# A Mamba-2 and gated-FFN layer on one core: last convolution taps shared between three engines, a causal mask by rectifier and triangle, and other orders up to the segments

## The chip, the cores and the metric

The kernel runs on one core of one Trainium2 chip. The metric is the device time of one execution in microseconds (us), the median of several runs. Five engines work side by side, each through its own list of instructions in the order written: PE (TensorE, matrix products and transposes), DVE (VectorE), ACT (ScalarE), POOL (GpSimd) and SP (which here only issues transfers). They are tied to each other by semaphores alone.

## The reference

Two sequences of 512 tokens, 256 channels. A gated feed-forward block, a Mamba-2 block, and the same feed-forward block again. Only the Mamba-2 block is touched by the change:

```python
zxbcdt = u @ in_proj_kernel
xBC = silu(causal_conv1d(xBC, conv1d_weight))       # 768 channels, 4 taps
dt = softplus(dt + dt_bias);  dA = dt * -exp(A_log)
Lmat = exp(segsum(dA))       # exp(cs[i] - cs[j]) for i >= j, 0 above the diagonal
Y_diag = einsum('bclgn,bcsgn,bgrcls,bcsgrp->bclgrp', C, B, Lmat, x * dt)
...                          # states handed from chunk to chunk give Y_off
y = (Y_diag + Y_off + x * D) * silu(z)
y = y * rsqrt(mean(y * y) + EPS) * norm_weight
return y @ out_proj_kernel
```

## The kernel before

The 1,024 tokens are 8 tiles of 128 (tiles 0 to 3 are the first sequence, 4 to 7 the second), and a chunk of the state recurrence is one such tile. Every engine's list is written out by hand at the end of its block: a row of calls of small helpers, `convolve(9)`, `state_weights()`, `sum_rows()` and so on. Within an engine that list is the order; between engines a helper waits on counting semaphores. The pieces that matter here:

- **Convolution.** Twelve pieces n = 0 to 11 (two sequences by six channel tiles of 128). PE projects piece n into one of three PSUM banks (`project`, L1087). ACT makes the first tap of it with its bias and puts it into one of three buffers `cv` (`tap0`, L665). DVE adds the other three taps, each a read of the bank and of `cv` (`convolve`, L1769). ACT puts silu of it into `xc` (`silu`, L683). `project(n)` waits until the taps of piece n-3 are done, `tap0(n)` until `silu(n-3)` is done. Between these calls PE makes the gate z (`gate_z`, L1100), which ACT passes through silu (`silu_z`, L694).
- **Sums and decays.** DVE prepares dt (`dt_start`, `dt_end`), ACT does the softplus and the exponentials (`softplus_exp`, `softplus_ln`, `decays`), each with a load of another table of functions. PE turns the cumulated sums (`turn_sums`), ACT rounds them into `cs_hi` (`split_sums`, L711), and DVE makes rows of them (`sum_rows`, L1785 to L1793). POOL spreads these into `seg_mov` and `seg_stat`.
- **Segments.** For each tile p in the order 3, 0, 7, 1, 2, 4, 5, 6, PE's `segments(p)` puts cs[i] - cs[j] for 8 heads into two banks (`seg_ps`, L1149) and adds to it a matrix `below` that is 0 on and under the diagonal and about -1e30 above (L1151). ACT's `exp_seg(p)` (L706) takes the exponential of all 1,024 columns into `E(p)`. PE's `b_by_c(p)` (L1168) makes B times C of the tile in bank 1, and DVE's `weights(p)` (L1836) multiplies `E(p)` by it. `within_chunk(p)` (L1182) is the product that takes the result. DVE's `chunk_sum` (L1893) and `gated_u` (L1900), ACT's `square` and `evac_u` (L736, L717), PE's `turn_u` and `project_out` (L1190, L1198) and DVE's `residual` (L1843) follow.
- **States.** PE turns x and B (`turn_x`, `turn_B`, L1128), which ACT and DVE carry out of PSUM (`evac_x`, L700; `evac_B`, L1799). DVE weights x (`weighted_x`, L1812), PE makes the new state (`new_state`, L1135), DVE advances it (`decayed_state`, `advance`), and `from_state` (L1175) and `state_part` (L1880) take it to the output. Bank 1 is handed on from `evac_x(5)` to `b_by_c(0)`.
- **The second thought.** The last token of each sequence (tiles 3 and 7) goes through a chain of four small FFN steps on PE, DVE, ACT and POOL (`thought_in` to `repeat_thought`, L920 to L1550). Everything after it needs its result. `weights(5)`, `weights(6)` and `weights(7)` stand on DVE between pieces of that chain.

```python
def segments(p):
    ...
    for j in range(2):
        pe.matmul(bank[2 + j], seg_stat[:, i, :], seg_mov[:, g, 4 * j:4 * (j + 1), :], start=True, stop=False)
    for j in range(2):
        last = pe.matmul(bank[2 + j], ident_b[:, :], below[:, :].unsqueeze(1).to_broadcast([P, 4, P]), start=False, stop=True)
```

## Time and profile before

| what | value |
|---|---|
| runs before: median (lowest to highest of 3) | 196.5 us (195.66 to 196.79) |
| the profiled execution's own time | 195.15 us |
| its span, first to last instruction | 193.4 us |
| PE, busy | 162.8 us (84%) |
| DVE, busy | 162.5 us (84%) |
| ACT, busy | 90.7 us (47%) |
| POOL, busy | 86.5 us (45%) |
| mean granted TensorE clock | 0.985 |

The span is what the trace shows; the profiled execution's own time is 1.75 us longer. No engine is busy all the time, so the shares over the whole span say little: the program runs through stages with different limits, and the stage has to be looked at where something is changed.

### The profile page before, as it was taken

What the parts mean: (1) busy time and instruction counts of PE and PEld (TensorE: products, weight loads), DVE (VectorE), ACT (ScalarE), POOL (GpSimd) and SP (SyncE); (2) the same over time, 40 slices, a digit from 0 to 9 for tenths busy, and PEclk for the clock granted to TensorE, in tenths of its full rate; (3) what the DMA queues carried; (4) which work ended last, traced back from release to release, by engine and by line L of the source; (5) the groups of instructions that cost most, each with busy time, mean ns of one, the idle gap of its engine ahead of it and who ended that gap; (6) DMA issues with size and microseconds to landing.
All of it is one profiled execution on the core that took longest, in us unless ns stands there. A gap on an engine that the chain in (4) does not pass through costs nothing. (4 is left out here: it accounts for less than half of the span.)

```text
span 193.4 us, 4338 instructions
## 1 busy us (share of the span) xinstructions
PE 162.8 (84%) x1570; PEld 130.8 (68%) x1570; DVE 162.5 (84%) x495; ACT 90.7 (47%) x158; POOL 86.5 (45%) x109
## 2 busy tenths in 40 slices
PE   2798547998978998999687999999999999999710
PEld 2798546887536876867444568795879899988600
DVE  1689888798989999899998797867799888738995
ACT  3664354444163685999958543622253212314310
POOL 4103042496281300000489999653644263437580
PEclk9999999999999999999999999999999999999985
DMA  4997600000000000000000000000000000000013
GB/s 127 360 277 249 250 3 3 3 0 2 0 0 0 5 0 0 0 0 3 2 0 2 0 0 3 0 0 0 3 2 3 3 3 2 3 2 27 31 54 108
DMA packets 6769, 7.41 MB, mean 38 GB/s; under 512 B 1590, under 2 KB 6236, under 8 KB 6748
## 3 DMA queue, kind: packets, MB, share of 16 engines
q1 hardware_dynamic: 6452, 6.08, 9.6%
q10 hardware_dynamic: 296, 1.05, 1.7%
q8 instruction: 13, 0.21, 0.5%
q14 instruction: 8, 0.07, 0.1%
HBM read 6.08 MB, written 1.05 MB: 37 GB/s over the span
## 5 line engine op out<-in xcount | busy, mean ns | idle before, releaser
L393 POOL TENSOR_TENSOR rstd<-ve,mhalf 128x2 f32<-128x2 f32 (+1 forms) x24 | 16.8, 702 | 23.0 <-DVE ve L1384 17.9
L1769 DVE SCALAR_TENSOR_TENSOR cv<-seg_ps,conv_w,cv 128x511 f32<-128x511 f32 (+2 forms) x24 | 17.7, 746 | 0.6
L393 POOL TENSOR_TENSOR rs<-vs,mhalf 128x2 f32<-128x2 f32 x9 | 7.3, 813 | 24.1 <-DVE vs L1500 20.1
L434 POOL TENSOR_TENSOR seg_mov<-cs_rows,head_of_row 128x1024 fp32r<-128x1024 f32 x2 | 3.8, 1898 | 27.4 <-DVE cs_rows L1793 27.4
L1198 PE MATMUL bank<-w_out,cv 128*128 128x256 f32 x64 | 15.4, 384 | 0.0
L1007 PE MATMUL bank<-Hh,w_d 128*128 128x24 bf16 x384 | 11.2, 177 | 4.6 <-DVE Hh L1536 4.5
L1007 PEld LDWEIGHTS bank<-Hh,w_d 128*128 128x128 bf16 x384 | 10.4, 99 | 6.5 <-DVE Hh L1536 6.3
L980 PE MATMUL bank<-T,w_d 128*128 128x24 bf16 (+1 forms) x384 | 11.4, 178 | 2.0 <-DVE T L1484 2.0
L1087 PE MATMUL seg_ps<-xnT,w_in 128*128 128x512 f32 x48 | 12.8, 404 | 0.3 <-DVE cv L1769 0.3
L1100 PE MATMUL bank<-w_in,xnT 128*128 128x512 f32 x48 | 12.6, 402 | 0.0
L1198 PEld LDWEIGHTS bank<-w_out,cv 128*128 128x128 f32 x64 | 11.5, 190 | 1.5 <-ACT cv L717 0.3
L980 PEld LDWEIGHTS bank<-T,w_d 128*128 128x128 bf16 x384 | 10.9, 100 | 2.3 <-DVE T L1484 2.3
L736 ACT ACTIVATE cv<-yd 128x512 f32<-128x512 f32 x8 | 5.0, 630 | 14.8 <-DVE yd L1900 14.7
L470 POOL TENSOR_TENSOR xc<-xc,yo 128x512 f32<-128x512 f32 x6 | 8.2, 1365 | 7.5 <-DVE yo L1880 7.5
L1087 PEld LDWEIGHTS seg_ps<-xnT,w_in 128*128 128x128 f32 x48 | 8.6, 188 | 2.8 <-DVE cv L1769 1.1
L1100 PEld LDWEIGHTS bank<-w_in,xnT 128*128 128x128 f32 x48 | 8.7, 188 | 1.8
L446 POOL TENSOR_TENSOR xt<-xt,dt 128x512 f32<-128x512 f32 x8 | 9.2, 1155 | 0.6
L452 POOL TENSOR_TENSOR xc<-xt,head_par 128x512 f32<-128x512 f32 x8 | 9.2, 1154 | 0.0
L1769 DVE SCALAR_TENSOR_TENSOR cv<-bank,conv_w,cv 128x511 f32<-128x511 f32 (+2 forms) x12 | 9.0, 746 | 0.3
L1556 DVE SCALAR_TENSOR_TENSOR sz<-sz,bank 128x256 f32<-128x256 f32 x16 | 6.4, 413 | 2.7 <-PE bank L1023 1.7
L1219 PE MATMUL seg_ps<-w_gate,xnT 128*128 128x256 f32 x32 | 8.4, 385 | 0.1
L393 POOL TENSOR_TENSOR sr<-se,mhalf 128x1 f32<-128x1 f32 x8 | 4.9, 616 | 7.6 <-DVE se L1905 7.6
(243 smaller groups left out, 481.8 us busy)
## 6 DMA issues: line engine op xcount, KB each, us to landing
E_Sd<-in_L_attn_in_proj_kernel SPq DMA_DIRECT2D x1, 1288.0 KB, 9.3
xc<-in_L_ffn_d_w ACTq DMA_DIRECT2D x2, 512.0 KB, 4.2
xc<-in_L_ffn_d_w SPq DMA_DIRECT2D x2, 512.0 KB, 5.4
x<-in_L_attn_u SPq DMA_DIRECT2D x2, 512.0 KB, 7.6
result<-x SPq DMA_DIRECT2D x8, 128.0 KB, 1.7
w_out<-n_L_attn_out_proj_kernel SPq DMA_DIRECT2D x1, 512.0 KB, 10.1
w_agg<-in_L_ffn_agg_w SPq DMA_DIRECT2D x1, 256.0 KB, 5.1
w_gate<-in_L_ffn_gate_w SPq DMA_DIRECT2D x1, 256.0 KB
```

Of the source, the lines that this page charges most:

```text
L393: return pool.tensor_tensor(dst, src, mhalf[:, 0:1].to_broadcast([P, n]), ALU.pow)
L446: return pool.tensor_tensor(dst.rearrange("p (h q) -> p h q", h=NH), src.rearrange("p (h q) -> p h q", h=NH), w.unsqueeze(2).to_broadcast( ...
L452: pool.tensor_tensor(by_channel_head(x_by_D(i)), xt[:, i, :].rearrange("p (t a q) -> p t a q", t=XT, q=HD), head_par[:, 2, :].rearrange("p ...
L470: pool.tensor_tensor(x_by_D(ORDER[p]), x_by_D(ORDER[p]), yo[:, offs(p) % 2, :].rearrange("p (t n) -> p t n", t=XT), ALU.add).then_inc(xo_d ...
L980: last = pe.matmul(bank[4][:, m * UW:m * UW + COPIES * width * NB], w_d1[:, c, t, m * P:(m + 1) * P], copies(T_high[:, t, 0:width, :]), st ...
L1007: last = pe.matmul(bank[5][:, AT_DOWN + m * DW:AT_DOWN + (m + 1) * DW], w_d2[:, c, t, m * P:(m + 1) * P], copies(H_high[:, t, :, :]), star ...
L1087: last = pe.matmul(bank[(2, 3, 4)[n % 3]], w_in[:, w, t, DI + ct * P:DI + (ct + 1) * P], xnT[:, x, t, b * L:(b + 1) * L], start=(t == 0 an ...
L1100: last = pe.matmul(bank[6 + n % 2], xnT[:, x, t, i * P:(i + 1) * P], w_in[:, w, t, 0:DI], start=(t == 0 and w + x == 0), stop=(t == KT - 1 ...
L1198: last = pe.matmul(bank[7][:, 0:D], uT[:, p % 2, t, :], w_out[:, t, :], start=(t == 0), stop=(t == XT - 1))
L1219: pe.matmul(dst, xnT2[:, p % 2, t, :], w_gate[:, t, :], start=(t == 0), stop=False)
L1556: dve.scalar_tensor_tensor(out=o[:, i, :], in0=sg[:, i, :], scalar=1.0, in1=bank[4][:, b * D:(b + 1) * D], op0=ALU.add, op1=ALU.mult).then ...
L1769: dve.scalar_tensor_tensor(out=dst, in0=bank[(2, 3, 4)[n % 3]][:, 0:L - k], scalar=conv_w[:, ct, CW - 1 - k:CW - k], in1=dst, op0=ALU.mult ...
```

## The change

1. Of the pieces 1, 3, 5, 7 and 9 (`POOLED`), DVE makes only two taps. The last is made by ACT (`last_tap`: the bank times one weight column, put into SBUF, right after `tap0`) and added to `cv` by POOL (`add_last_tap`). `silu` of these pieces waits for POOL, and DVE's `convolve` of them starts when ACT has made the last tap.
2. The products with `below` go, as does `below` itself. ACT takes the rectifier of minus the segment (`floor_seg`, out of PSUM into `E(p)`), then the exponential of minus that, in place (`exp_floor`). DVE multiplies B times C by a triangle of ones, in place in bank 1 (`mask`), ahead of each `weights`. `segments(p+1)` waits for the rectifier instead of the exponential.
3. The order up to the segments: the first two B tiles are turned and carried out as a pair, `evac_B(2)` and `weighted_x` of state 2 stand ahead of `convolve(11)`, `gate_z(7)` moves up on PE, `silu_z(5)` to `silu_z(7)` move up on ACT and `silu(9)` moves down, `seg_stationary(0)` goes ahead of `seg_moving(1)`, `segments(0)` and `turn_x(5)` move up.
4. Some semaphores are merged, and of the two halvings by ACT at the start the one of `bet` goes first.

```diff
+        POOLED = (1, 3, 5, 7, 9)
+        last_tap = xt[:, NT - 2:NT, :]
...
+            def add_last_tap(n):
+                j = POOLED.index(n)
+                pool.wait_ge(last_tap_done, j + 1)
+                pool.wait_ge(conv_done, taps_before(n + 1))
+                pool.tensor_tensor(cv[:, n % 3, CW - 1:L], cv[:, n % 3, CW - 1:L], last_tap[:, j % 2, 0:L - CW + 1], ALU.add).then_inc(pooled_done, 1)
...
+                if n in POOLED:
+                    j = POOLED.index(n)
+                    if j >= 2:
+                        act.wait_ge(pooled_done, j - 1)
+                    act.activation(last_tap[:, j % 2, 0:L - CW + 1], bank[(2, 3, 4)[n % 3]][:, 0:L - CW + 1], ACT.Copy,
+                                   scale=conv_w[:, ct, 0:1]).then_inc(last_tap_done, 1)
...
-            def exp_seg(p):
+            def floor_seg(p):
                 act.wait_ge(seg_ready, p + 1)
                 if p >= E_BUFFERS:
                     act.wait_ge(y_ps, p - E_BUFFERS + 1)
-                act.activation(E(p).rearrange("p h l -> p (h l)"), seg_ps[:, :], ACT.Exp).then_inc(E_done, 1)
+                act.activation(E(p).rearrange("p h l -> p (h l)"), seg_ps[:, :], ACT.Relu, scale=-1.0).then_inc(seg_floor, 1)
+
+            def exp_floor(p):
+                act.wait_ge(seg_floor, p + 1)
+                flat_E = E(p).rearrange("p h l -> p (h l)")
+                act.activation(flat_E, flat_E, ACT.Exp, scale=-1.0).then_inc(E_done, 1)
...
                 for j in range(2):
-                    pe.matmul(bank[2 + j], seg_stat[:, i, :], seg_mov[:, g, 4 * j:4 * (j + 1), :], start=True, stop=False)
-                for j in range(2):
-                    last = pe.matmul(bank[2 + j], ident_b[:, :], below[:, :].unsqueeze(1).to_broadcast([P, 4, P]), start=False, stop=True)
+                    last = pe.matmul(bank[2 + j], seg_stat[:, i, :], seg_mov[:, g, 4 * j:4 * (j + 1), :], start=True, stop=True)
...
-                dve.tensor_scalar(below[:, :], tri[:, :], -1.0, 1e30, ALU.add, ALU.mult).then_inc(row_of, 1)
...
-                for k in range(1, CW):
+                if n in POOLED:
+                    dve.wait_ge(last_tap_done, POOLED.index(n) + 1)
+                for k in range(1, CW - (n in POOLED)):
...
+            def mask(p):
+                dve.wait_ge(G_ps, p + 1)
+                dve.tensor_tensor(bank[1][:, 0:P], bank[1][:, 0:P], tri[:, :], ALU.mult).then_inc(masked_done, 1)
+
             def weights(p):
                 dve.wait_ge(E_done, p + 1)
-                dve.wait_ge(G_ps, p + 1)
+                dve.wait_ge(masked_done, p + 1)
```

ACT, from the second return of the silu table (behind `split_sums`) to the first exponential of the segments. `xc<-cv` is silu, `cv<-bank` tap0, `xt<-bank` evac_x, `sz<-bank` silu_z. Before:

```order
L683 ACT_TABLE_LOAD
L683 ACTIVATE xc<-cv 128x512 x2
L665 ACTIVATE cv<-bank,cols,conv_w 128x512
L700 ACTIVATE xt<-bank 128x512 x2
L694 ACTIVATE sz<-bank 128x512 x2
L683 ACTIVATE xc<-cv 128x512
L694 ACTIVATE sz<-bank 128x512
L683 ACTIVATE xc<-cv 128x512
L700 ACTIVATE xt<-bank 128x512
L706 ACT_TABLE_LOAD
L706 ACTIVATE E_Sd<-seg_ps 128x1024
```

Now:

```order
L711 ACT_TABLE_LOAD
L711 ACTIVATE xc<-cv 128x512
L722 ACTIVATE sz<-bank 128x512
L685 ACTIVATE cv<-bank,cols,conv_w 128x512
L730 ACTIVATE xt<-bank 128x512 x2
L722 ACTIVATE sz<-bank 128x512 x2
L711 ACTIVATE xc<-cv 128x512 x2
L730 ACTIVATE xt<-bank 128x512 x2
L711 ACTIVATE xc<-cv 128x512
L736 ACTIVATE E_Sd<-seg_ps 128x1024
L741 ACT_TABLE_LOAD
L741 ACTIVATE E_Sd<-E_Sd 128x1024
```

One silu of z stands earlier, `silu(9)` later, two `evac_x` ahead of the last silu; the rectifier (L736) comes before the table of the exponential (L741), which then has a second pass of its own.

DVE, from the weighting of the first two states to the first decay of a state (`Bt<-bank` is evac_B, `xw<-bank` weighted_x, `cv` the taps, `x<-bank` advance(0), `E_Sd<-x` decayed_state(1)). Before:

```order
L1812 TENSOR_TENSOR xw<-bank,wd 128x512 x2
L1799 COPY Bt<-bank 128x128
L1769 SCALAR_TENSOR_TENSOR cv<-seg_ps,conv_w,cv 128x511
L1769 SCALAR_TENSOR_TENSOR cv<-seg_ps,conv_w,cv 128x510
L1769 SCALAR_TENSOR_TENSOR cv<-seg_ps,conv_w,cv 128x509
L1769 SCALAR_TENSOR_TENSOR cv<-bank,conv_w,cv 128x511
L1769 SCALAR_TENSOR_TENSOR cv<-bank,conv_w,cv 128x510
L1769 SCALAR_TENSOR_TENSOR cv<-bank,conv_w,cv 128x509
L1828 COPY x<-bank 128x512
L1812 TENSOR_TENSOR xw<-bank,wd 128x512
L1799 COPY Bt<-bank 128x128 x2
L1820 TENSOR_TENSOR E_Sd<-x,dec 128x512
```

Now:

```order
L1862 TENSOR_TENSOR xw<-bank,wd 128x512 x2
L1816 SCALAR_TENSOR_TENSOR cv<-seg_ps,conv_w,cv 128x511
L1816 SCALAR_TENSOR_TENSOR cv<-seg_ps,conv_w,cv 128x510
L1816 SCALAR_TENSOR_TENSOR cv<-seg_ps,conv_w,cv 128x509
L1849 COPY Bt<-bank 128x128
L1862 TENSOR_TENSOR xw<-bank,wd 128x512
L1816 SCALAR_TENSOR_TENSOR cv<-bank,conv_w,cv 128x511
L1816 SCALAR_TENSOR_TENSOR cv<-bank,conv_w,cv 128x510
L1816 SCALAR_TENSOR_TENSOR cv<-bank,conv_w,cv 128x509
L1878 COPY x<-bank 128x512
L1849 COPY Bt<-bank 128x128
L1870 TENSOR_TENSOR E_Sd<-x,dec 128x512
```

The pieces 10 and 11 keep all their taps; `evac_B(2)` and the third weighting stand between them, and one of the small copies is gone.

## Rows read from the trace of the kernel before

**Rows 1.** Busy time by stage: stretch, its length, PE, PEld, DVE, ACT, POOL, clock, DMA.

```profile
66.00:79.40 13.40, 12.48 (x65) 9.72 (x64) 12.63 (x22) 9.69 (x17) 0.69 (x1) 1.00 0.00 1
79.40:97.60 18.20, 16.10 (x80) 12.56 (x80) 17.43 (x35) 17.89 (x30) 2.85 (x2) 1.00 0.01 1
97.60:109.60 12.00, 10.06 (x42) 5.31 (x41) 10.19 (x17) 7.60 (x12) 11.16 (x11) 1.00 0.00 1
109.60:139.70 30.10, 29.43 (x175) 21.65 (x173) 23.78 (x48) 10.80 (x17) 21.89 (x24) 1.00 0.00 1
139.70:168.00 28.30, 28.05 (x533) 25.42 (x533) 25.31 (x102) 7.88 (x19) 11.70 (x16) 1.00 0.01 3
```

**Rows 2.** Groups by line and shape: count, busy us, mean ns, idle before.

```profile
L1769 DVE SCALAR_TENSOR_TENSOR cv<-seg_ps,conv_w,cv 128x509 f32<-128x509 f32 x8 | 6.0, 747 | 0.3
...
L665 ACT ACTIVATE cv<-seg_ps,cols,conv_w 128x512 f32<-128x512 f32 x8 | 6.2, 772 | 1.4 <-PE seg_ps L1087 1.4
...
L700 ACT ACTIVATE xt<-bank 128x512 f32<-128x512 f32 x8 | 4.6, 597 | 2.9 <-DVE xw L1812 2.9
...
L706 ACT ACTIVATE E_Sd<-seg_ps 128x1024 f32<-128x1024 f32 x4 | 4.1, 1024 | 6.2 <-PE seg_ps L1151 6.2
...
L1799 DVE COPY Bt<-bank 128x128 f32<-128x128 f32 x6 | 1.7, 284 | 0.5 <-PE bank L1128 0.5
...
L1843 DVE SCALAR_TENSOR_TENSOR x<-bank,sr,x 128x256 f32<-128x256 f32 x8 | 3.8, 481 | 1.0 <-PE bank L1198 1.0
...
L470 POOL TENSOR_TENSOR xc<-xc,yo 128x512 f32<-128x512 f32 x6 | 8.2, 1365 | 7.5 <-DVE yo L1880 7.5
```

**Rows 3.** Timeline of ACT: start us, length us, engine, line, operation, idle before.

```profile
70.54 0.76 ACT L665 ACTIVATE cv<-bank,cols,conv_w 128x512 f32<-128x512 f32 x1
...
78.69 0.78 ACT L665 ACTIVATE cv<-seg_ps,cols,conv_w 128x512 f32<-128x512 f32 x1 [0.43 <-PE seg_ps L1087]
...
92.09 0.36 ACT L711 ACTIVATE cs_hi<-bank 128x256 fp32r<-128x256 f32 x1
...
102.54 1.28 ACT L706 ACT_TABLE_LOAD   x1
...
117.79 1.02 ACT L706 ACTIVATE E_more<-seg_ps 128x1024 f32<-128x1024 f32 x1 [1.90 <-PE seg_ps L1151]
118.71 0.62 ACT L736 ACTIVATE cv<-yd 128x512 f32<-128x512 f32 x1
```

**Rows 4.** Timeline of DVE up to the second thought, same columns.

```profile
39.28 0.25 DVE L1639 TENSOR_SCALAR below<-tri 128x128 bf16<-128x128 f32 x1
...
71.66 2.31 DVE L1769 SCALAR_TENSOR_TENSOR cv<-bank,conv_w,cv 128x511 f32<-128x511 f32 x3
...
92.64 0.47 DVE L1785 TENSOR_SCALAR cs_rows<-bank,quarter 128x256 f32<-128x256 f32 x1
...
102.51 0.29 DVE L1799 COPY Bt<-bank 128x128 f32<-128x128 f32 x1 [0.48 <-PE bank L1128]
...
109.62 1.22 DVE L1836 TENSOR_TENSOR E_Sd<-E_Sd,bank 128x1024 f32<-128x1024 f32 x1 [0.62 <-PE bank L1168]
```

**Rows 5.** Timeline of PE, the segments of p = 6 and what follows.

```profile
131.98 0.72 PE L1149 MATMUL seg_ps<-seg_mov,seg_stat 128*128 128x512 f32 x2
132.54 0.61 PE L1151 MATMUL seg_ps<-below,ident_b 128*128 128x512 bf16 x2
132.98 1.02 PE L1175 MATMUL bank<-x,xc 128*128 128x512 f32 x2
```

**Rows 6.** Timeline of DVE in the second thought: `weights(5)`, `weights(6)` and what stands behind them.

```profile
138.57 1.21 DVE L1836 TENSOR_TENSOR E_more<-E_more,bank 128x1024 f32<-128x1024 f32 x1
139.69 0.15 DVE L1470 TENSOR_TENSOR T<-th,bank 128x4 f32<-128x4 f32 x1
...
145.46 1.22 DVE L1836 TENSOR_TENSOR E_Sd<-E_Sd,bank 128x1024 f32<-128x1024 f32 x1
146.59 0.17 DVE L1534 TENSOR_TENSOR Hh<-Hh 128x16 f32<-128x16 f32 x1
```

More of the change, by code:

```diff
@@ L81, in macaron_program @@
         tri = sb("tri", [P, P])
-        below = sb("below", [P, P], BF16)
         quarter = sb("quarter", [P, 9])
@@ L244, in macaron_program, with taps_before @@
         xw = sb("xw", [P, 2, DI])
+        POOLED = (1, 3, 5, 7, 9)
+        def taps_before(n):
+            return (CW - 1) * n - sum(m < n for m in POOLED)
+        last_tap = xt[:, NT - 2:NT, :]
         XDT_ORDER = [0, 1, 2, 4, 3, 5, 6, 7]
@@ L620, in halve_affine @@
                 act.wait_ge(ld_aff, all_of(2))
-                act.activation(gam[:, :], gam[:, :], ACT.Copy, scale=0.5).then_inc(gamma_ready, 1)
-                act.activation(bet[:, :], bet[:, :], ACT.Copy, scale=0.5).then_inc(beta_ready, 1)
+                act.activation(bet[:, :], bet[:, :], ACT.Copy, scale=0.5).then_inc(affine_ready, 1)
+                act.activation(gam[:, :], gam[:, :], ACT.Copy, scale=0.5).then_inc(affine_ready, 1)
             act.wait_ge(consts_zeroed, 6)
-            act.activation(warm[:, :], mhalf[:, :], ACT.Gelu).then_inc(warm_done, 1)
+            act.activation(warm[:, :], mhalf[:, :], ACT.Gelu)
             act.activation(ones_r[:, :], ones[:, :], ACT.Copy).then_inc(ones_r_done, 1)
@@ L785, in _ @@
             silu(8)
-            silu(9)
+            silu_z(5)
             tap0(11)
@@ L789, in _ @@
             evac_x(1)
-            silu_z(5)
             silu_z(6)
+            silu_z(7)
+            silu(9)
             silu(10)
-            silu_z(7)
+            evac_x(2)
+            evac_x(3)
             silu(11)
-            evac_x(2)
-            exp_seg(0)
-            evac_x(3)
+            floor_seg(0)
+            exp_floor(0)
             evac_x(4)
-            exp_seg(1)
+            floor_seg(1)
+            exp_floor(1)
             evac_x(5)
-            exp_seg(2)
+            floor_seg(2)
+            exp_floor(2)
             evac_x(6)
             evac_x(7)
-            exp_seg(3)
-            exp_seg(4)
+            floor_seg(3)
+            exp_floor(3)
+            floor_seg(4)
+            exp_floor(4)
             square(0)
             evac_u(0)
-            exp_seg(5)
+            floor_seg(5)
+            exp_floor(5)
             square(1)
@@ L1122, in turn_B, with turn_B_first_pair @@
                 pe.wait_ge(xc_done, CT * (i // NC) + XT + 1)
-                if n > 0:
-                    pe.wait_ge(Bt_done, n)
-                else:
-                    pe.wait_ge(cs_done, 2)
-                    pe.wait_ge(rest_done, 1)
-                pe.transpose(bank[5][:, 0:P], xc[:, XT, i * P:(i + 1) * P], ident[:, :]).then_inc(Bt_ps, 1)
+                pe.wait_ge(Bt_done, n)
+                pe.transpose(bank[5][:, 0:P], xc[:, XT, i * P:(i + 1) * P], ident[:, :]).then_inc(Bt_ps, 1)
+            def turn_B_first_pair():
+                pe.wait_ge(xc_done, XT + 1)
+                pe.wait_ge(cs_done, 2)
+                pe.wait_ge(rest_done, 1)
+                for n in range(2):
+                    pe.transpose(bank[5][:, n * P:(n + 1) * P], xc[:, XT, STATES[n] * P:(STATES[n] + 1) * P], ident[:, :]).then_inc(Bt_ps, 1)
             def new_state(n):
@@ L1213, in gate2 @@
                 if p < 2:
[L1214 removed]
+                    pe.wait_ge(seg_floor, NT)
                 else:
@@ L1988, in _ @@
             state_part(0)
+            mask(0)
             weights(0)
@@ L1994, in _ @@
             advance(4)
+            mask(1)
             weights(1)
@@ L1999, in _ @@
             gated_u(0)
+            mask(2)
             weights(2)
@@ L2002, in _ @@
             state_part(2)
+            mask(3)
             weights(3)
@@ L2018, in _ @@
             stats_in(2)
+            mask(4)
             weights(4)
@@ L2026, in _ @@
             second_thought()
+            mask(5)
             weights(5)
@@ L2037, in _ @@
             gated_u(4)
+            mask(6)
             weights(6)
@@ L2051, in _ @@
             step_hidden(STEPS + 1)
+            mask(7)
             weights(7)
```

114 lines of the change are left out of this document (64 added, 50 removed).

## The prediction

> **What bounds the kernel now.** I read the trace in this order: the busy time by stage, because shares over the whole span mix stages with different limits; then the timelines of ACT, DVE and PE through the convolution, where four engines hand work to each other; then the groups by shape, for prices.
>
> The table by stage [rows 1] shows four things. From 66.0 to 79.4 us DVE, with the taps, is busy 12.63 of 13.40 and PE 12.48: these two set the pace, and ACT has 3.7 us free. From 79.4 to 97.6 us DVE still looks full (17.43 of 18.20), but **ACT is fuller**: 17.89, so 0.3 us are free in 18. From 109.6 to 139.7 us PE is the bound (29.43 of 30.10) and DVE has 6.3 us of waits. From 139.7 to 168.0 us the second thought runs as a chain through PE, DVE and ACT, and what stands on DVE between two of its links delays it. The granted clock is 1.00 in all of these, so it plays no part.
>
> **Taps taken from DVE.** Five taps of 747 ns [rows 2] are 3.7 us less of DVE. Five last taps come to ACT. Such a one reads the bank and multiplies by one column. The plain copy out of PSUM took 597 ns, tap0 with two columns 772 ns [rows 2]: the bounds; I take the middle, 0.68. From start to start an ACT instruction costs 0.1 less than its length (117.79 plus 1.02 is 118.81, the next began at 118.71 [rows 3]), so 0.6 each, 0.5 to 0.7.
>
> Three of the five fall before 79.4 us, into ACT's 3.7 free us, and cost nothing. Does the shorter DVE work there bring the next stage forward? Piece 1 loses its tap, 0.75; but taps of piece 2 need tap0(2), which ended at 70.54 + 0.76 = 71.30, and they began at 71.66 [rows 3, 4]. So they come only 0.35 earlier, and with them the projection of piece 5 and PE's row of products behind it, at whose end tap0(6) waited 0.43 for PE at 78.69 [rows 3]. The taps of pieces 1 and 3 therefore give 0.35, not 1.5.
>
> From tap0(6) on ACT runs without a gap to `cs_hi` at 92.09 [rows 3], with three table loads between. There the last taps of 7 and 9 are put in: +1.2 (1.0 to 1.4). So `cs_hi` comes at 92.09 - 0.35 + 1.2 = 92.95. `sum_rows` on DVE waits for it (it began at 92.64, 0.19 after the end of `cs_hi` [rows 3, 4]) and begins near 93.4: **0.8 later than before**, though DVE has lost four taps (3.0 us) by then. It waits where it used to work. POOL's five adds (1.37 each, by its add of two 512-wide operands [rows 2]) lie in its idle time (0.69 and 2.85 busy [rows 1]); the silu behind each stands two or more ACT instructions later, so it does not wait. If that cover went, each would cost about 1.
>
> **New orders.** Pieces 10 and 11 keep three taps. `evac_B(2)` and the third weighting only change places with `convolve(11)`. What goes is the 0.48 that DVE waited for PE's B tile at 102.51 [rows 4]: the same work was done at 102.03 and now is at 102.03 + 0.8 = 102.83, which is +0.3 against 102.51. Against that, of this work only `advance(0)` (0.6) now stands behind `convolve(11)`, which so ends near 102.2, and silu(11) on ACT waits for it. Behind it stand, up to `evac_x(5)`: rectifier 0, a table load of 1.28 [rows 3], exponential 0, `evac_x(4)`, rectifier 1, exponential 1: with 0.92 per pass, 0.55 per copy, 0.53 for the silu and 0.1 where a pass waits for the one before it, 102.35 + 0.53 + 0.92 + 1.4 + 0.92 + 0.55 + 2.05 + 0.6 is about 109.3. `b_by_c(0)` waits for that bank; with half a microsecond to its result (DVE waited 0.62 there [rows 4]) and a mask, `weights(0)` starts at 110.1 instead of 109.62 [rows 4]: **+0.5**.
>
> **The mask.** On PE the products with `below` took 0.44 per tile (132.54 to 132.98 [rows 5]), 3.5 us over eight. ACT gets eight passes of about 1.02 [rows 2] more, 8.2 us. DVE gets eight multiplications of 128 columns in PSUM, and `weights` waits for each, so nothing of it overlaps. The 128-wide copy out of PSUM took 284 ns, the 256-wide operation with a PSUM and an SBUF input 481 ns [rows 2]; I take 0.30, nearest to the first, with 0.2 to 0.5 as bounds.
>
> From 109.6 to 139.7 us, five of these products (segments 3 to 7) go: -2.2 on the engine that bounds. Not all arrives. Masks 1 and 2 lie in DVE's waits for PE. Masks 3 and 4 (+0.6) stand between DVE and what PE waits for, `project_out(0)` and the thought's last token; square(0), behind rectifier and exponential of tile 4 on ACT, delays DVE by some 0.3. PE's row also waits for DVE's `gated_u`, so segments 5 gives nothing: I count segments 3, 4, 6, 7, -1.8, against +0.6, +0.3, and 0.4 that ends in the wait for segments 7, which still wait for a pass of ACT. That is **-0.5** (-1.5 to +0.5), which makes up for the +0.5 before it.
>
> In the second thought there is no segment left to save, and masks 5, 6 and 7 stand on DVE right ahead of links of the chain: `weights(5)` ended as `thought_centred` began at 139.69, `weights(6)` as `step_gelu` began at 146.59 [rows 6], and `weights(7)` stands in the same place one step on. Three times 0.30 is **+0.9** (0.6 to 1.5). After that nothing is changed.
>
> Last, `below` was made at 39.28, 0.25 long [rows 4], on a DVE without gaps: **-0.2** (0 to -0.2). The merged semaphores and the order of `bet` and `gam` change no wait that was reached: 0.
>
> **Sum.** -0.2 + 0.5 - 0.5 + 0.9 = +0.7 us. Span 193.4 to 194.1, own time 195.15 to 195.9. The profiled execution lies 1.35 under the median of 196.5; I carry the difference over: **197.2 us**. About 0.5%, 1.0 us, is what a measurement of this kernel can tell from no change.
>
> **Rivals.**
>
> *Faster: the taps come through.* If the last taps cost ACT less than 0.5, or ACT gets its stretch earlier than I have it, `cs_hi` is no longer late and PE becomes the bound between 79.4 and 97.6 us. PE is busy 16.10 of 18.20 there [rows 1], so at most 2.1 can be had, instead of +0.8: 2.9 less than the sum, 194.3 us. For it speaks that DVE really is relieved by 3.7; against it that ACT has 0.3 free. Beside it stands the Trainium skill, Perfetto Trace Analysis, "Optimizing Scalar/DVE Operations": if DVE is saturated, moving work to Scalar or even GpSimd may make sense; over the whole span (DVE 84%, ACT 47%) that would give this rival's time. The same page, "Optimization Strategy", says that the most contended engine changes between regimes; by that rule the stretch decides, and there the trace has ACT ahead.
>
> *Slower: ACT's second pass gets into the row of squares.* At 117.79 the exponential of tile 4 ended just ahead of square(0) at 118.71 [rows 3]. If PE does not come earlier with segments 4, the second pass moves square(0) by 1.1, and DVE, whose `mean_square(0)` waits for it, holds `state_part(2)`, the next weights and `gated_u(1)` behind it. That puts +0.8 in place of the -0.5, and at the next tile the same again in part, +0.3: 1.6 over the sum, 198.8 us. It decides if segments 4 end later than about 117.2.
>
> *No effect.* The masks may be short (0.2) and the three in the thought may fall into waits for the gelu of ACT; then the tail costs 0.3 and the whole comes to about 0: 196.5 us.
>
> **How the numbers follow.** Forecast 0.46, with a range of its own of 196.5 to 198.0: 0.30 of it within the bound, 0.16 above. Taps come through 0.24 (0.22 faster, 0.02 same). Second pass 0.20 (0.19 slower, 0.01 same). No effect 0.10 (0.08 same, 0.02 faster). So faster 0.24, same 0.41, slower 0.35. The range reaches from the faster rival's 194.3 to a little over the slower one's: 194.2 to 199.0.
>
> **What would show it.** Right: DVE idle by about 2.5 us between 77 and 93.5, before `dt_start`, `convolve(8)` and `sum_rows`; ACT without a gap over the same time, `cs_hi` near 93; `weights(0)` near 110; `thought_centred(1)` 0.2 to 0.5 later than before, `step_gelu` after weights 7 later by 0.7 to 1.0. Wrong: `sum_rows` earlier than 92, masks outside 0.2 to 0.5, or a gain that is still there at `weights(0)`.

## The result, and the profile after

The changed kernel took 197.84, 197.93 and 198.09 us in three executions, with spans of 196.1 to 196.4 us; the kernel before had a median of 195.66 us over nine. The ratio is 1.0098, with a 95% interval of 1.0058 to 1.0138: slower by about 1%. Six more executions of the changed kernel, left out of that comparison, took 202.7 to 203.1 us at a mean granted clock of 0.945 to 0.948 in place of 0.982 to 0.989; what they are is told near the end. The profiled execution took 197.84 us, span 196.1, against 195.15 and 193.4 before: **+2.7 us** where the prediction's sum had +0.7.

The busy time by stage answers to [rows 1]; the columns are the same.

```profile
66.00:79.40 13.40, 12.60 (x66) 10.06 (x65) 11.51 (x22) 11.61 (x20) 2.87 (x3) 1.00 0.00 0
79.40:97.60 18.20, 16.30 (x81) 12.74 (x80) 15.67 (x30) 17.94 (x30) 5.53 (x5) 1.00 0.00 1
97.60:109.60 12.00, 7.64 (x33) 4.12 (x32) 10.42 (x17) 10.15 (x15) 11.69 (x11) 1.00 0.00 1
109.60:139.70 30.10, 26.75 (x156) 19.50 (x154) 25.05 (x49) 16.71 (x23) 20.43 (x23) 1.00 0.00 1
139.70:168.00 28.30, 27.48 (x485) 24.34 (x485) 25.85 (x104) 7.57 (x18) 12.27 (x17) 1.00 0.01 3
```

DVE is relieved up to 97.6 us (27.2 busy, 30.1 before) and ACT stays full (17.94 of 18.20). From 109.6 to 139.7 PE is no longer the bound: 26.75 in place of 29.43. Yet the stage became longer, not shorter.

The timeline of DVE up to `weights(0)` shows the first half of the prediction. The bracket at the end is the wait ahead of the row and what ended it.

```profile
78.95 0.23 DVE L1791 TENSOR_TENSOR dtv<-bank,head_par 128x64 f32<-128x64 f32 x1 [1.16 <-PE bank L1111]
...
86.99 2.32 DVE L1816 SCALAR_TENSOR_TENSOR cv<-bank,conv_w,cv 128x511 f32<-128x511 f32 x3 [0.87 <-ACT cv L685]
...
92.64 0.35 DVE L1853 TENSOR_TENSOR wd<-dtl,dt 128x64 f32<-128x64 f32 x1 [0.96 <-ACT dtl L717]
93.06 0.48 DVE L1832 TENSOR_SCALAR cs_rows<-bank,quarter 128x256 f32<-128x256 f32 x1
...
109.79 0.30 DVE L1886 TENSOR_TENSOR bank<-bank,tri 128x128 f32<-128x128 f32 x1 [0.71 <-PE bank L1215]
110.19 1.22 DVE L1891 TENSOR_TENSOR E_Sd<-E_Sd,bank 128x1024 f32<-128x1024 f32 x1
```

And on ACT a shared last tap and `cs_hi`:

```profile
88.56 0.68 ACT L691 ACTIVATE xt<-seg_ps,conv_w 128x509 f32<-128x509 f32 x1
...
92.66 0.36 ACT L746 ACTIVATE cs_hi<-bank 128x256 fp32r<-128x256 f32 x1
```

DVE waits 1.16, 0.87 and 0.96 us where it used to work on taps. `sum_rows` starts at 93.06 (92.64 in [rows 4]) and `weights(0)` at 110.19 (109.62): +0.57, as forecast.

Behind that the loss begins. DVE's timeline, first of the kernel before (rows that were not shown), then of the changed one: two decays, a gate and the weights of tile 3.

```profile
112.26 0.86 DVE L1820 TENSOR_TENSOR E_Sd<-x,dec 128x512 f32<-128x512 f32 x1
...
115.17 0.68 DVE L1820 TENSOR_TENSOR E_Sd<-S_more,dec 128x512 f32<-128x512 f32 x1
...
117.81 0.69 DVE L1900 TENSOR_TENSOR yd<-yd,sz 128x512 f32<-128x512 f32 x1
...
121.05 1.21 DVE L1836 TENSOR_TENSOR E_more<-E_more,bank 128x1024 f32<-128x1024 f32 x1
...
133.37 1.21 DVE L1836 TENSOR_TENSOR E_more<-E_more,bank 128x1024 f32<-128x1024 f32 x1
...
153.56 0.17 DVE L1534 TENSOR_TENSOR Hh<-Hh 128x16 f32<-128x16 f32 x1
```

```profile
112.72 1.70 DVE L1870 TENSOR_TENSOR E_Sd<-x,dec 128x512 f32<-128x512 f32 x1
...
116.67 1.33 DVE L1870 TENSOR_TENSOR E_Sd<-S_more,dec 128x512 f32<-128x512 f32 x1
...
119.11 1.33 DVE L1955 TENSOR_TENSOR yd<-yd,sz 128x512 f32<-128x512 f32 x1
...
123.03 1.22 DVE L1891 TENSOR_TENSOR E_more<-E_more,bank 128x1024 f32<-128x1024 f32 x1
...
135.13 0.29 DVE L1886 TENSOR_TENSOR bank<-bank,tri 128x128 f32<-128x128 f32 x1
135.52 1.22 DVE L1891 TENSOR_TENSOR E_more<-E_more,bank 128x1024 f32<-128x1024 f32 x1
...
141.98 0.15 DVE L1516 TENSOR_TENSOR T<-th,bank 128x4 f32<-128x4 f32 x1
...
148.93 0.17 DVE L1580 TENSOR_TENSOR Hh<-Hh 128x16 f32<-128x16 f32 x1
...
156.23 0.17 DVE L1580 TENSOR_TENSOR Hh<-Hh 128x16 f32<-128x16 f32 x1
```

The same three instructions, `decayed_state(4)`, `decayed_state(5)` and `gated_u(0)`, take 1.70, 1.33 and 1.33 us in place of 0.86, 0.68 and 0.69: 4.36 against 2.23. From `weights(0)` to `weights(3)` it is 12.84 us (11.43 before), with no wait of DVE for another engine between. What POOL does in the changed kernel at these moments:

```profile
112.60 1.27 POOL L483 TENSOR_TENSOR xc<-xc,yo 128x512 f32<-128x512 f32 x1
...
116.41 1.04 POOL L465 TENSOR_TENSOR xc<-xt,head_par 128x512 f32<-128x512 f32 x1
...
118.86 1.04 POOL L465 TENSOR_TENSOR xc<-xt,head_par 128x512 f32<-128x512 f32 x1
```

They end at 113.87, 117.45 and 119.90; the three instructions of DVE at 114.42, 118.00 and 120.44: each time 0.54 or 0.55 later, a little less than the length of an undisturbed one (0.68, of which 0.6 from its start to the next start). POOL's row of products has hardly moved: its addition starts at 112.60 (112.53 before). DVE's `decayed_state(4)` comes 0.46 later than before, and so now begins behind the start of that addition and no longer ahead of it. So the theory to test: **a DVE instruction with both inputs in SBUF that meets a running POOL instruction waits for that one's end**, and the first triangle and what else delays `weights(0)` have shifted DVE against POOL so that it meets long instructions early.

| From, to | before, us | after, us | difference |
|---|---|---|---|
| start, `weights(0)` | 109.62 | 110.19 | +0.57 |
| `weights(0)`, `weights(3)` | 11.43 | 12.84 | +1.41 |
| `weights(3)`, `weights(4)` | 12.32 | 12.49 | +0.17 |
| `weights(4)`, second `step_gelu` | 20.19 | 20.71 | +0.52 |
| second `step_gelu`, end of the span | 39.84 | 39.87 | +0.03 |

### The profile page after: what moved, and what is told of

It reads as the page before. It is cut to its first block and busy times, and to the rows that moved or that the text cites. A ratio compares the mean times of both kernels' runs of the same rounds, so it can differ in the third digit from the quotient of the medians.

```text
span 196.1 us, 4344 instructions
## 1 busy us (share of the span) xinstructions
PE 160.3 (82%) x1553; PEld 129.6 (66%) x1554; DVE 163.8 (84%) x496; ACT 101.3 (52%) x171; POOL 91.7 (47%) x114
## 5 line engine op out<-in xcount | busy, mean ns | idle before, releaser
L1816 DVE SCALAR_TENSOR_TENSOR cv<-seg_ps,conv_w,cv 128x511 f32<-128x511 f32 (+2 forms) x20 | 14.8, 746 | 0.4
L441 POOL TENSOR_TENSOR cv<-cv,xt 128x509 f32<-128x509 f32 x5 | 5.4, 1089 | 20.3 <-DVE cv L1816 20.3
L465 POOL TENSOR_TENSOR xc<-xt,head_par 128x512 f32<-128x512 f32 x8 | 9.7, 1211 | 0.0
L1816 DVE SCALAR_TENSOR_TENSOR cv<-bank,conv_w,cv 128x511 f32<-128x511 f32 (+2 forms) x11 | 8.2, 748 | 1.5 <-ACT cv L685 1.2
L1229 PE MATMUL bank<-xt,E_Sd 128*128 128x64 f32 x64 | 7.8, 275 | 1.2 <-DVE yd L1948 0.7
L1229 PEld LDWEIGHTS bank<-xt,E_Sd 128*128 128x128 f32 x64 | 7.5, 192 | 2.0 <-issue 2.0
```

Of the source, the lines that this page charges most:

```text
L441: pool.tensor_tensor(cv[:, n % 3, CW - 1:L], cv[:, n % 3, CW - 1:L], last_tap[:, j % 2, 0:L - CW + 1], ALU.add).then_inc(pooled_done, 1)
L465: pool.tensor_tensor(by_channel_head(x_by_D(i)), xt[:, i, :].rearrange("p (t a q) -> p t a q", t=XT, q=HD), head_par[:, 2, :].rearrange("p ...
L1229: last = pe.matmul(bank[6][:, h * HD:(h + 1) * HD], E(p)[:, h, :], xt[:, ORDER[p], h * HD:(h + 1) * HD], start=True, stop=True)
L1816: dve.scalar_tensor_tensor(out=dst, in0=bank[(2, 3, 4)[n % 3]][:, 0:L - k], scalar=conv_w[:, ct, CW - 1 - k:CW - k], in1=dst, op0=ALU.mult ...
```

## The experiments

The theories. **A**: the loss is behind `weights(0)`, triangles on DVE plus the meetings with POOL. **B**: the shared taps lose. **C**: PE sets the pace there and hides DVE's growth. **D**: the three DVE instructions are long for a reason other than POOL. **E**: the lower clock comes from PE's work having become thin. As the clock differs from execution to execution, the last table compares spans at a mean clock of 0.985 or more.

### One part alone

e1_products_back: the mask products are back on PE, with one exponential per tile and no triangle; taps and orders stay.

```diff
-                    last = pe.matmul(bank[2 + j], seg_stat..., start=True, stop=True)
+                    pe.matmul(bank[2 + j], seg_stat..., start=True, stop=False)
+                for j in range(2):
+                    last = pe.matmul(bank[2 + j], ident_b[:, :], below..., start=False, stop=True)
...
```

> The causal mask goes back to the matrix products of the kernel before, with one exponential pass and no triangle on VectorE; the shared last taps and the new order up to the segments stay. Theory A (the loss of 2.7 us sits behind weights(0): eight triangles at 0.40 us each on VectorE, and VectorE instructions with two SBUF inputs stretched by GpSimd's products from 112.7 us on): the span comes to 193.0 to 194.2 us, weights(0) starts at 109.7 or earlier, and weights(3) is back near 121. Theory B (the shared taps lose in ScalarE's full stretch and the mask is neutral): the span stays at 194.8 or above with weights(0) at 110.1. On the granted clock: TensorE was busy 2.5 us of the 6 between 102 and 108 in the changed kernel and 5.2 us before; if that thin stretch is where the clock falls in the runs with a mean of 0.945, this kernel, with 0.44 us per product back in it, shows fewer or none of them.

Twelve executions, 195.20 to 197.00 us, median 195.77; ratio to before 1.0005 (0.9978 to 1.0032). Six spans at a clock of 0.985 or more: 193.2 to 193.6, before 193.0 to 193.6. So the loss is in the mask, and taps and orders are worth nothing either way once PE carries the mask: A. No mean clock is under 0.974. The profiled execution has a fall of the clock ahead of `weights(0)` (111.50), so that mark can't be read from it. Behind the fall, `weights(0)` to `weights(3)` takes 11.46 us (11.43 before), although `decayed_state(4)` meets POOL there too and takes 1.43.

e2_taps_whole: the taps are back on DVE, the new mask and orders stay.

```diff
-        POOLED = (1, 3, 5, 7, 9)
+        POOLED = ()
...
```

> All taps go back to VectorE (no last tap on ScalarE, no addition on GpSimd); the rectifier, the triangle and the new orders stay. Theory A (the loss is the triangles and the stretched VectorE instructions behind weights(0)): the span stays at 195.0 to 196.5 us, and decayed_state(4), decayed_state(5) and gated_u(0) still take over 3.0 us together (4.36 in the changed kernel, 2.23 before). Theory B (the shared taps are the loss): 193.2 to 194.3 us. On the clock: as many runs near 0.945 as in the changed kernel, since TensorE's thin stretch from 102 to 108 stays.

Six executions, 200.75 to 203.33 us, all at a clock of 0.945 to 0.961, so the times say nothing on A against B. The rows do: the three instructions take 0.80, 1.12 and 1.33 us, 3.25 together, and `weights(0)` to `weights(3)` takes 12.39. The stretch stays long without the taps. `weights(0)` starts at 109.73, 0.46 ahead of the changed kernel, but the clock of this execution had fallen between 107 and 111 us, so that mark is no price of the taps.

### The meeting with POOL

e3_quiet_gpsimd: POOL's products for tiles 5 to 7 and its first addition are cut to 8 columns; the rest of these columns is left out of the computation.

```diff
+                if i >= 5:
+                    pool.tensor_tensor(x_by_D(i)[:, 0, 0:NH], xt[:, i, 0:NH], head_par[:, 2, :], ALU.mult)
+                    ...
+                    return
```

> GpSimd's products with D and with dt for the tokens of tiles 5, 6 and 7, and its first addition of the state part, are cut to their first 8 columns, so GpSimd is nearly idle from about 112.6 us on; the rest of those columns is left out of the computation. Everything else is the changed kernel. Theory A: decayed_state(4), decayed_state(5) and gated_u(0) fall from 1.70, 1.33 and 1.33 us to 0.68 to 0.70 each, and the span falls by 1.4 to 2.3 us to 193.8 to 194.7. Rival C (VectorE's length there is not what sets the end, TensorE's chain of within_chunk does): the three fall, the span by less than 0.5. Rival D (they are long for another reason, such as a wait that the trace counts as work): they stay above 1.2 us.

DVE's timeline of that run:

```profile
112.85 0.68 DVE L1879 TENSOR_TENSOR E_Sd<-x,dec 128x512 f32<-128x512 f32 x1
...
116.09 0.69 DVE L1879 TENSOR_TENSOR E_Sd<-S_more,dec 128x512 f32<-128x512 f32 x1
...
117.95 0.69 DVE L1964 TENSOR_TENSOR yd<-yd,sz 128x512 f32<-128x512 f32 x1
...
121.51 1.22 DVE L1900 TENSOR_TENSOR E_more<-E_more,bank 128x1024 f32<-128x1024 f32 x1
```

All three are back at 0.68 or 0.69, and `weights(0)` (110.32) to `weights(3)` is 11.19 us, 1.65 less than 12.84; to `weights(4)` it is 23.68, against 25.33 and 23.75 before. Rival D falls, and rival C as far as `weights(4)`. Whether the whole 1.65 reaches the end, where A forecast 1.4 to 2.3, this run does not show: three of the four executions had the low clock (in the profiled one it fell behind 136 us, after these rows), and the fourth, at 0.976, has a span of 195.1, 1.0 less than the changed kernel.

e4_decay_from_psum: the decays of the two new states read PSUM, ahead of the copy.

```diff
-                dve.tensor_tensor(heads(Sd[:, n % 2, :]), heads(state(i - 1)), ...
+                first = (i - 1) % NC == 0
...
+                dve.tensor_tensor(heads(Sd[:, n % 2, :]), heads(bank[6 + (n - 1) % 2] if first else state(i - 1)), ...
...
```

> decayed_state(1) and decayed_state(4) read the new state from its PSUM bank, ahead of the copy to SBUF (advance(0), advance(3)), in place of reading the copy; the copy follows. Nothing else changes. Theory A, in the form that two SBUF inputs are the condition: decayed_state(4) falls from 1.70 to about 0.68 us although GpSimd works beside it, and the span falls by 0.5 to 1.1 us to 195.0 to 195.6. If GpSimd's presence alone stretched it, it stays at 1.2 or above and the span within 0.2 of 196.1.

DVE's and then POOL's timeline:

```profile
111.28 0.68 DVE L1875 TENSOR_TENSOR E_Sd<-bank,dec 128x512 f32<-128x512 f32 x1
...
114.97 0.30 DVE L1891 TENSOR_TENSOR bank<-bank,tri 128x128 f32<-128x128 f32 x1 [1.02 <-PE bank L1215]
...
116.52 0.69 DVE L1875 TENSOR_TENSOR E_Sd<-S_more,dec 128x512 f32<-128x512 f32 x1
```

```profile
111.11 1.04 POOL L459 TENSOR_TENSOR xt<-xt,dt 128x512 f32<-128x512 f32 x1
```

`decayed_state(4)` takes 0.68 us although POOL runs a product from 111.11 to 112.15 beside it: with one input in PSUM there is no meeting. The one span at a clock of 0.985 is 195.4, 0.7 less, as expected, but not by the way expected. The 1.02 us taken away come back nearly whole as a wait of 1.02 for PE, which now gets its B tile later (it waits 0.46 for it, up to 113.46): `weights(1)` is only 0.10 earlier against `weights(0)`. The gain stands one step on, where `decayed_state(5)`, still with two inputs in SBUF, now begins between two POOL instructions and takes 0.69 in place of 1.33. `weights(0)` to `weights(3)` is 12.09, 0.75 less.

e12_gpsimd_halves: POOL does the same work in two halves each.

```diff
+                    for k in range(2):
+                        last = pool.tensor_tensor(by_channel_head(x_by_D(i)[:, ts, :]), xt[:, i, cols]..., ALU.mult)
...
```

> The changed kernel with GpSimd's two products for tiles 5, 6 and 7 and its first addition of the state part each made in two halves of 256 columns (14 instructions of some 0.6 us for 7 of 1.04 to 1.50). Theory A, in the form that 35 stretched VectorE instructions of the runs so far have (one that meets a running GpSimd instruction ends 0.54 to 0.56 us after that one's end): decayed_state(4), decayed_state(5) and gated_u(0) still end 0.55 us after the end of some GpSimd instruction, but of a short one, so none takes over 1.25 us and the three together 2.1 to 3.3 us (4.36 before); weights(3) comes 0.5 to 1.5 us earlier against weights(0) than the 12.84 us of the changed kernel. Rival (GpSimd slows VectorE in proportion to the time both work, whatever the length of its instructions): together 4 us or more, weights(0) to weights(3) 12.6 or more. GpSimd's own pass ends some 1 us later, near 122.5. The clock falls as in the changed kernel in part of the executions.

DVE's and then POOL's timeline:

```profile
112.66 1.16 DVE L1891 TENSOR_TENSOR E_Sd<-x,dec 128x512 f32<-128x512 f32 x1
...
116.07 0.73 DVE L1891 TENSOR_TENSOR E_Sd<-S_more,dec 128x512 f32<-128x512 f32 x1
...
117.97 0.99 DVE L1976 TENSOR_TENSOR yd<-yd,sz 128x512 f32<-128x512 f32 x1
...
121.55 1.22 DVE L1912 TENSOR_TENSOR E_more<-E_more,bank 128x1024 f32<-128x1024 f32 x1
```

```profile
115.64 0.62 POOL L476 TENSOR_TENSOR xt<-xt,dt 128x256 f32<-128x256 f32 x1
...
117.81 0.61 POOL L468 TENSOR_TENSOR xc<-xt,head_par 128x256 f32<-128x256 f32 x1
```

The two halves end at 116.26 and 118.42, `decayed_state(5)` and `gated_u(0)` at 116.80 and 118.96: again 0.54 behind, but behind short instructions. Together the three take 2.88 us, `weights(0)` to `weights(3)` 11.42, and the span at the full clock 195.3 (two executions), 0.8 less than the changed kernel. Shorter instructions on POOL, not less work, gave that. `gated_u(1)` now meets a whole addition of POOL and takes 1.32, so of the 1.42 gained up to `weights(3)` 0.79 is left at `weights(4)`.

### The triangle, and the taps beside it

For the next three, two products without use were added per `segments(p)`, where the mask products stood. e5_filled:

```diff
+                for j in range(2):
+                    pe.matmul(bank[2 + j], ident_b[:, :], ident_b[:, :].unsqueeze(1).to_broadcast([P, 4, P]), start=True, stop=True)
                 for j in range(2):
                     last = pe.matmul(bank[2 + j], seg_stat..., start=True, stop=True)
```

> The changed kernel with two matrix products per segments(p) added ahead of its own two (identity by identity, overwritten at once): the same TensorE time, at the same places, as the mask products of the kernel before, and no use in the result. Theory E (in the runs with a mean granted clock near 0.945 the clock falls because TensorE's work is thin where the mask products stood, between 102 and 137 us): no run, or one in six, near 0.945, and the fast ones at 197.8 to 198.6 us (span 196.1 to 196.9: the added 0.44 us per product stand mostly in TensorE's waits). Rival (the clock falls for a reason that has nothing to do with those products): half of the runs or more at a mean below 0.96, 199 us or above, as in the changed kernel.

Six executions, 197.95 to 199.86 us, mean clocks 0.971 to 0.988. None is near 0.945. But four of the six are under 0.980; the profiled one of these has a shorter fall, from 107 to 111 us. One execution, at 0.988, is within E's range of times: its span is 196.2, that of the changed kernel, so the products cost no time there themselves.

e6_no_triangle is the same without the triangles, so the causal mask is left out of the computation:

```diff
-            mask(0)
...
-                dve.wait_ge(masked_done, p + 1)
+                dve.wait_ge(G_ps, p + 1)
```

> As e5_filled, but without the eight triangles on VectorE: the causal mask is left out of the computation. Theory A (VectorE is the bound behind weights(0), the triangles cost 0.40 us each there): weights(3) comes 1.2 to 1.6 us and weights(4) 1.6 to 2.0 us earlier against weights(0) than in e5_filled, and the span falls by 1.5 to 2.4 us against it. Rival C (TensorE sets the pace there and the triangles fill VectorE's waits, as the prediction had it for masks 1 to 4): the span falls by less than 1.0 us.

DVE's timeline of that run:

```profile
113.68 1.46 DVE L1872 TENSOR_TENSOR E_Sd<-x,dec 128x512 f32<-128x512 f32 x1
...
116.97 0.69 DVE L1872 TENSOR_TENSOR E_Sd<-S_more,dec 128x512 f32<-128x512 f32 x1
...
119.28 0.83 DVE L1957 TENSOR_TENSOR yd<-yd,sz 128x512 f32<-128x512 f32 x1
```

Twelve executions, 195.46 to 197.51 us; four spans at full clock, 193.2 to 193.6: **2.6 to 3.0 less** than the one with the triangles, and level with the kernel before. (Over all twelve the ratio to the kernel before is 1.0044, 1.0016 to 1.0072.) A's range was 1.5 to 2.4. So rectifier and second pass cost nothing that can be seen in the spans, and without the triangles the loss is gone. Of A's forecast for the marks only half came: in the two profiled executions, both with the short fall near 108 us, `weights(3)` comes 0.40 and `weights(4)` 0.81 us earlier against `weights(0)`, not 1.2 to 1.6 and 1.6 to 2.0. `weights(0)` itself comes 1.07 earlier, and 0.62 is gained behind `weights(4)`. The triangles' own 8 x 0.40 is 3.2 at most; a part of it lies in waits, and a part of the loss is the meetings that they bring about: without them `decayed_state(5)` and `gated_u(0)` take 0.69 and 0.83 in place of 1.33 and 1.45, though `decayed_state(4)` takes 1.46 in place of 1.23. How the loss divides between the triangles' own time and the meetings is not shown.

e7_taps_whole_filled has the added products again, with `POOLED = ()`:

> As e2_taps_whole (all taps on VectorE), with the added products of e5_filled. The prediction's term for the taps was +0.5 us up to weights(0). If they cost that, weights(0) starts near 109.6 and the span is 0.3 to 0.8 us under e5_filled's. If the taps give what they take away from VectorE (Theory: the taps come through), the span is 1 us or more over it. e1_products_back, at the time of the kernel before, speaks for a difference within 0.5 us.

Six executions, 197.31 to 198.90 us; the one span at full clock is 195.6, 0.6 under e5_filled, in the range forecast for a cost of the taps, with one execution on either side. `weights(0)` is at 110.31 where 109.6 was expected, but again behind a short fall of the clock (108 to 111 us). With the mask on PE (e1_products_back) no such cost is to be seen; what hides it there is not shown.

### Towards a better kernel

e8_products_psum has the edits of e1_products_back and e4_decay_from_psum together:

> e1_products_back (mask products, shared taps, new orders) with the decays of e4_decay_from_psum. Its clock undisturbed, e1_products_back ran at the time of the kernel before; the two decays that read PSUM take 0.68 us in place of about 1.0 and 0.86. Theory A: 0.3 to 0.7 us under the kernel before, ratio 0.9965 to 0.9985. If TensorE sets the pace there, ratio 1.000 within 0.001.

Median 195.71 us, ratio 1.0006 (0.9977 to 1.0036), spans at full clock 193.2 to 193.5. Nothing gained: A's forecast misses, and that of the rival, a ratio of 1.000 within 0.001 because PE sets the pace, comes. `gated_u(0)` is at 0.68 here and `decayed_state(4)` at 0.69, but `weights(0)` to `weights(3)` is 12.08, as DVE waited 1.09, 0.76 and 0.76 us for PE in it.

e9_before_psum is the kernel before, with the decays from PSUM (the code is that of e4_decay_from_psum):

```diff
-            advance(0)
             weighted_x(STATES.index(2))
             evac_B(2)
-            evac_B(3)
             decayed_state(1)
+            advance(0)
+            evac_B(3)
...
+            decayed_state(4)
             advance(3)
```

> The kernel before, with decayed_state(1) and decayed_state(4) reading PSUM ahead of the copies, and the evacuations for state 2 set ahead of decayed_state(1). Theory A (VectorE's order is the bound from weights(0) back to the states): decayed_state(1) 0.68 in place of 1.01 us, decayed_state(4) 0.68 in place of 0.86, the wait of 0.48 ahead of evac_B(3) gone; weights(0) 0.3 to 0.8 us earlier and the span 0.3 to 0.9 us shorter, ratio 0.9955 to 0.9985. Rival C (TensorE's G(0) or the exponential sets weights(0)): ratio 0.999 to 1.001.

Median 194.96 us against 195.49 of the kernel before on the same chip, lowest 194.27 against 194.95; ratio 0.9979 (0.9952 to 1.0006). `weights(0)` starts at 108.42, 1.2 earlier, but only 0.8 is left at `weights(4)` (132.57): the decay ahead of the copy sets PE's next B tile back (PE waits 0.61 for it), and DVE then waits 1.10 for PE ahead of `weights(1)`; `decayed_state(5)` and `gated_u(0)` now meet POOL (1.12 and 1.06). Its lowest time and its median are the lowest of all, but the interval holds 1: it can't be told from the kernel before.

e10_before_psum_busy adds to that `keep_busy(4)`, ahead of `turn_B(3)`:

```diff
+            def keep_busy(k):
+                pe.wait_ge(conv_done, (CW - 1) * NB * CT)
+                for _ in range(k):
+                    pe.matmul(bank[4], ident_b[:, :], w_d1[:, 0, 0, 0:512], start=True, stop=True)
```

> e9_before_psum with four idle products on TensorE (a free PSUM bank, no use in the result) where it waits for VectorE between 100.6 and 102 us. Theory E (the clock falls for some 4 us near 107 in part of the executions because TensorE's work is thin from 94 to 106): the share of executions with a mean clock under 0.980 falls from about four in ten to none or one in six, and the median comes within 0.3 us of the lowest; the lowest is that of e9_before_psum within 0.3 us. If that short fall has another cause, the share stays.

Median 195.23 us, ratio 0.9982 (0.9957 to 1.0008). Two of twelve executions are under a clock of 0.980, as in the run without the products, against seven of 23 of the kernel before, and the median lies 0.65 over the lowest, where E forecast 0.3: this does not settle what makes the short fall of that kernel.

e11_mended has the edits of e4_decay_from_psum and e5_filled, and on PE:

```diff
+            keep_busy(4)
             new_state(2)
...
+            keep_busy(4)
             from_state(0)
```

> The changed kernel with the products of e5_filled, the decays of e4_decay_from_psum, and four idle products each ahead of new_state(2) and from_state(0), where TensorE waited 1.0 and 2.6 us. Theory E: neither the fall near 107 us nor that near 137; all executions at a mean clock of 0.980 or above. Theory A: what is left over the kernel before are the triangles and the shared taps less the two decays, 1.2 to 2.2 us: 196.2 to 197.4 us, lowest and median within 0.5 us of one another. Rival: the idle products delay TensorE's own work and weights(0) comes after 110.6.

Six executions, 197.57 to 198.03 us, ratio 1.0108 (1.0082 to 1.0134), mean clocks 0.985 to 0.990; the profiled one has neither fall. A forecast 196.2 to 197.4 us, so it misses. DVE's timeline shows why so little of the stretched time came back:

```profile
115.10 0.30 DVE L1901 TENSOR_TENSOR bank<-bank,tri 128x128 f32<-128x128 f32 x1 [1.02 <-PE bank L1223]
...
121.66 0.15 DVE L1975 TENSOR_SCALAR se<-ss 128x1 f32<-128x1 f32 x1 [0.34 <-ACT cv L771]
```

The three instructions take 2.21 us, but waits of 1.02 and 0.40 for PE and 0.34 for ACT stand in their place; `weights(0)` to `weights(3)` is 12.47.

| Kernel | spans at a clock of 0.985 or more, us (count) | executions under 0.970 |
|---|---|---|
| before, beside these runs | 193.0 to 193.6 (28) | 0 of 70 |
| changed | 196.1 to 196.4 (2) | 6 of 9 |
| e1_products_back | 193.2 to 193.6 (6) | 0 of 12 |
| e2_taps_whole | none | 6 of 6 |
| e3_quiet_gpsimd | none | 3 of 4 |
| e4_decay_from_psum | 195.4 (1) | 3 of 6 |
| e5_filled | 196.2 (1) | 0 of 6 |
| e6_no_triangle | 193.2 to 193.6 (4) | 0 of 12 |
| e7_taps_whole_filled | 195.6 (1) | 0 of 6 |
| e8_products_psum | 193.2 to 193.5 (7) | 0 of 12 |
| e9_before_psum | 192.5 to 193.3 (5) | 0 of 12 |
| e10_before_psum_busy | 192.7 to 193.7 (6) | 0 of 12 |
| e11_mended | 195.7 to 196.2 (6) | 0 of 6 |
| e12_gpsimd_halves | 195.3 (2) | 2 of 4 |

## Why the prediction was right, and where it was wrong

**Right in the time, for a wrong reason.** 197.2 us was forecast and 197.8 to 198.1 came, inside the range; but slower by over 0.5% had only 0.35. The sum was 2.0 us short, and 1.35 us of that was made up by carrying the profiled execution over to the median of 196.5. More executions of the kernel before have medians of 195.5 to 196.0: the three first ones were high. That 197.2 lies so near is luck: against the median of nine, 195.66, the change came to +1.9 us (ratio 1.0098), not +0.7.

**`below`** -0.2: conv(0) starts 0.13 earlier (66.41 against 66.54). Right.

**Taps.** 0.68 us per last tap: measured 0.68. DVE idle by 2.5 us ahead of `dt_start`, `convolve(8)` and `sum_rows`: 2.99. `cs_hi` 92.95 (the terms add up to 92.94): 92.66; `sum_rows` 93.4: 93.06. POOL's add 1.37: 1.09. Right, a little too dear; e7_taps_whole_filled agrees with the size, by one execution.

**New orders, +0.5.** `weights(0)` at 110.1: 110.19, and by the way foretold, rectifier, table load, passes, `evac_x(5)` (108.57 on ACT), `b_by_c(0)`, mask. Right.

**The stage from 109.6 to 139.7, -0.5: this step failed.** It came to +1.58 between `weights(0)` and `weights(4)`. That the masks fit into DVE's waits holds: with POOL quiet (e3_quiet_gpsimd) the same stretch takes 23.68 us, 0.07 less than before, although four masks and the second passes of ACT are in it. (The kernel before has two meetings with POOL there itself, 0.86 and 0.93 long; of the -0.5 no more than this 0.07 came even so.) What failed is the tacit assumption under "Masks 1 and 2 lie in DVE's waits for PE", that every other instruction on DVE keeps its length when it moves. Three met POOL's products and took 2.13 us more, of which 1.65 reached `weights(3)`. The rows of before had it in view: its decays take 0.68 to 1.27 us, and in each that is longer the end is 0.55 behind the end of a POOL instruction. A meeting need not cost time, where DVE has a wait left to take it up: in e1_products_back `decayed_state(4)` takes 1.43, and `weights(0)` to `weights(3)` is 11.46, that of the kernel before.

**A mask costs 0.40, not 0.30**, from its start to the start of `weights`: 0.30 of work and 0.10 of waiting for itself. It was 0.30 (0.2 to 0.5) in the prediction.

**Second thought, +0.9: measured +0.52.** `thought_centred(1)` +0.14 against `weights(4)`, then +0.05 and +0.33. Masks 5 and 6 mostly fell into waits; mask 7 did not. The sign and place are right, the size was too large. The two signs given for it came out wrong as they stand: `thought_centred(1)` is 2.29 later than before (0.2 to 0.5 was said) and the second `step_gelu` 2.67 (0.7 to 1.0), because the loss of the stage before is in both.

**The clock "plays no part": wrong** for the kernel as it runs. The 1.00 of [rows 1] is that of one execution of the kernel before. That the change takes 3.5 us of work from PE was priced as time saved, not as work that the clock stands on.

**The rivals.** *Taps come through*: no trace of it, in a stretch where ACT is busy 17.94 of 18.20 us. The Trainium skill, Perfetto Trace Analysis, "Optimizing Scalar/DVE Operations", says that offloading a saturated DVE to Scalar may make sense; here that did not pay. The Trainium skill, Perfetto Trace Analysis, "Optimization Strategy", has the most contended engine change from regime to regime; that was the better guide here. *Second pass*: its condition was met (segments 4 ended at 118.07, later than 117.2), but square(0) at 120.48 waited for DVE's `gated_u(0)`, which ended at 120.44, not for the pass, which ended at 120.23. Where DVE is not late the price is 0.34 (e11_mended), 0.77 (e6_no_triangle), not 1.1 and 0.3 more.

## What to carry to other kernels

When a change shifts DVE against POOL, list the DVE instructions with both inputs in SBUF that will run beside a POOL row, and price each at up to the length of one POOL instruction; one input read from PSUM takes that away, and POOL instructions of half the length shorten it. Then ask what the engine waits for next: here most of what one such edit gave came back as a wait for PE. Moving work off an engine that bounds pays only where the engine that receives it has free time in that stretch and where what becomes the bound next isn't close behind. Before work is taken from PE, ask whether PE's clock stands on it, and measure several executions: one profile shows one of them.
